# First attention units loaded and ordered inside the first stage, keys reordered on GpSimd, loads on two queues

### What is the reference?

```
h = patches(x) @ W.T + b                       # [64, 36, 256]
n = layernorm(h)
Q, K, V = (n @ w + c for w, c in ((wq, bq), (wk, bk), (wv, bv)))
Q, K, V = (t.reshape(64 * 16, 36, 16) for t in (Q, K, V))
ctx = (softmax(Q @ K.T / sqrt(16)) @ V).reshape(64, 36, 256)
h = h + layernorm(ctx @ wo + bo + n) * gamma + beta
h = h + experts(layernorm(h))                  # 8 experts, 9 tokens of each image per expert
```

### Which lines change?

The loads of attention units 0 and 1 move from the last two units of the first stage to its units 5 and 7. In the first stage GpSimd now orders the keys of attention unit 0 after unit 7 and blocks them after units 8 and 9. TensorE computes the first two score groups ahead of the last unit's projection, VectorE clears the banks, orders the queries and does these groups' maximum and subtraction, and ScalarE their exponent, all in the first stage. In the attention stage GpSimd orders all keys, through one buffer; ScalarE issues the loads of Q and K; SyncE stores a unit's contexts before it loads the next values. The loops of SyncE and GpSimd over the first stage are unrolled. The functions of the softmax move outward with the same bodies and are left out below; so are `exponent` and `scores`, which only gain the engine and `Kbd` as arguments.

```diff
-        Kc = [sb(stage, f"Kc{k}", [P, HEADS * N]) for k in range(2)]
+        Kc = sb(stage, "Kc", [P, HEADS * N])
         SC, PT, PV = bank_pair, bank[6:8], bank[4:6]
+        mx = [sb(stage, f"mx{k}", [ROWS, 2, AB]) for k in range(2)]
+        pr = [sb(stage, f"probs{k}", [ROWS, 2, AB, N]) for k in range(2)]
...
-        def order_keys(eng, copy, i, par, uses):
-            eng.wait_ge(s_q_in[par], uses * 2 * 16)
-            if not (isinstance(i, int) and i < 2):
-                eng.wait_ge(s_Kbd, (i - 1) * 4)
-            copy(Kc[par][:].rearrange("p (t j) -> p t j", j=HEADS),
-                 kst[par][:].rearrange("p j t -> p t j")).then_inc(s_Kc, 1)
+        def order_keys(pool, i, par, uses):
+            pool.wait_ge(s_q_in[par], uses * 2 * 16)
+            if not (isinstance(i, int) and i == 0):
+                pool.wait_ge(s_Kbd, i * 4)
+            part_waits(pool)
+            nc.gpsimd.tensor_copy(Kc[:].rearrange("p (t j) -> p t j", j=HEADS),
+                                  kst[par][:].rearrange("p j t -> p t j")).then_inc(s_Kc, 1)
...
-        def block_keys(Kbd, par, quarters=range(4)):
+        def block_keys(pool, Kbd, i, quarters=range(4)):
+            pool.wait_ge(s_Kc, i + 1)
             mask = mk[:, M_M8:M_M8 + AB].unsqueeze(1).unsqueeze(3).to_broadcast([P, 4, AB, N])
-            kg = Kc[par][:].rearrange("p (g k) -> p g k", k=N)
+            kg = Kc[:].rearrange("p (g k) -> p g k", k=N)
             for q in quarters:
                 nc.gpsimd.tensor_tensor(Kbd[:, 4 * q:4 * q + 4], mask,
                                         kg[:, 4 * q:4 * q + 4, :].unsqueeze(2).to_broadcast([P, 4, AB, N]),
                                         ALU.mult).then_inc(s_Kbd, 1)
...
                             store_projected(sp, i - 1)
-                        if isinstance(i, int) and i >= NU - 2:
-                            k = i - (NU - 2)
+                        if i in (5, 7):
+                            k = (i - 5) // 2
                             sp.wait_ge(s_qkst, 64 * 3)
                             sp.wait_ge(s_vst, 16 * 3)
                             sp.wait_ge(s_one, 2)
                             load_qk(sp, k, k)
                             load_v(sp, k, k)
-                    over_units(sp, body)
+                    for i in range(NU):
+                        body(i, i % 2, i // 2 + 1)
...
                         nc.gpsimd.tensor_tensor(x1b[:, bass.ds(i * 2, 2), :], x1s[:], two(bo_bc), ALU.add).then_inc(s_x1b, 1)
-                    over_units(pool, body)
-                    pool.wait_ge(s_Kc, 1)
-                    block_keys(Kbd0, 0, (0, 1))
+                    for i in range(NU):
+                        body(i, i % 2, i // 2 + 1)
+                        if i == NU - 4:
+                            order_keys(pool, 0, 0, 1)
+                        if i in (NU - 3, NU - 2):
+                            block_keys(pool, Kbd0, 0, (0, 1) if i == NU - 3 else (2, 3))
...
                     over_units(pe, body)
+                    pe.wait_ge(s_zb, 4)
+                    scores(pe, Kbd0, 0, 0, 0)
+                    scores(pe, Kbd0, 0, 0, 1)
                     turn_normed(NU - 1)
                     project(NU - 1)
...
                     copy_normed(NU - 1)
+                    exponent(act, 0, 0, 0)
                     queries_keys(NU - 1)
+                    exponent(act, 0, 0, 1)
...
                     def body(i, par, uses):
                         if not (last_unit(i) or isinstance(i, int) and i == 0):
                             regroup(i + 1, 1 - par, uses + par)
+                        if last_unit(i):
+                            order_queries(dve, nc.vector.tensor_copy, 0, 0, 1)
+                            for k in range(4):
+                                nc.vector.memset(bank[k][:], 0.0).then_inc(s_zb, 1)
                         dve.wait_ge(s_hP, i + 1)
                         dve.wait_ge(s_hb, i)
                         dve.wait_ge(s_x1, i)
...
                     over_units(dve, body)
                     low_normed(NU - 1)
-                    order_keys(dve, nc.vector.tensor_copy, 0, 0, 1)
-                    order_queries(dve, nc.vector.tensor_copy, 0, 0, 1)
-                    dve.wait_ge(s_pTl, NU * 3)
+                    find_max(dve, 0, 0, 0)
+                    subtract_max(dve, 0, 0, 0)
+                    find_max(dve, 0, 0, 1)
+                    subtract_max(dve, 0, 0, 1)
                     copy_values(NU - 1)
                     dve.wait_ge(s_vc, NU)
-                    for k in range(6):
-                        fill = 1.0 if k in (4, 5) else 0.0
-                        nc.vector.memset(bank[k][:], fill).then_inc(s_zb, 1)
+                    for k in (4, 5):
+                        nc.vector.memset(bank[k][:], 1.0).then_inc(s_zb, 1)
...
                     def body(i, par, uses):
-                        if not (isinstance(i, int) and i >= AU - 2):
-                            sp.wait_ge(s_Kc, i + 1)
-                            sp.wait_ge(s_Qc, i + 1)
-                            if isinstance(i, int) and i == 0:
-                                sp.wait_ge(s_qkst, 64 * NU)
-                                sp.wait_ge(s_vst, 16 * NU)
-                            load_qk(sp, i + 2, par)
                         if isinstance(i, int) and i == 0:
                             return
+                        store_contexts(sp, i - 1, 1 - par)
                         if not (isinstance(i, int) and i == AU - 1):
+                            if isinstance(i, int) and i == 1:
+                                sp.wait_ge(s_vst, 16 * NU)
                             sp.wait_ge(s_PV, i * AQ)
                             part_waits(sp)
                             load_v(sp, i + 1, 1 - par)
-                        store_contexts(sp, i - 1, 1 - par)
                     over_units(sp, body, AU)
...
                     nc.gpsimd.memset(pad[:], 0.0).then_inc(s_pad, 1)
-                    block_keys(Kbd0, 0, (2, 3))
                     def body(i, par, uses):
                         if not (isinstance(i, int) and i == AU - 1):
-                            pool.wait_ge(s_Kc, i + 2)
+                            order_keys(pool, i + 1, 1 - par, uses + par)
                             if not (isinstance(i, int) and i == 0):
                                 pool.wait_ge(s_S, i * AQ)
-                            block_keys(Kbd[1 - par], 1 - par)
+                            block_keys(pool, Kbd[1 - par], i + 1)
                     over_units(pool, body, AU)
...
                     def body(i, par, uses):
+                        if not (isinstance(i, int) and i >= AU - 2):
+                            act.wait_ge(s_Kc, i + 1)
+                            act.wait_ge(s_Qc, i + 1)
+                            act.wait_ge(s_qkst, 64 * ((8 * i + 23) // UB + 1 if isinstance(i, int) and i < 2 else NU))
+                            part_waits(act)
+                            load_qk(act, i + 2, par)
                         for q in range(AQ):
                             nxt, nxt2 = pair(i, par, q + 1), pair(i, par, q + 2)
                             if nxt:
                                 copy_turned(*nxt)
                             if nxt2:
-                                exponent(*nxt2)
+                                exponent(act, *nxt2)
                             if isinstance(i, int) and i == 0 and q == 0:
-                                order_keys(act, copy, 1, 1, 1)
                                 order_queries(act, copy, 1, 1, 1)
                             if not (isinstance(i, int) and i >= AU - 2):
-                                if q == 1:
-                                    order_keys(act, copy, i + 2, par, uses + 1)
-                                if q == 2:
+                                if q == 3:
                                     order_queries(act, copy, i + 2, par, uses + 1)
-                    exponent(0, 0, 0)
-                    exponent(0, 0, 1)
                     copy_turned(0, 0, 0)
                     over_units(act, body, AU)
```

More of the change, by code:

```diff
@@ L225, in block_keys, with scores, scores_of, find_max @@
                                         ALU.mult).then_inc(s_Kbd, 1)
+        def scores(pe, Kbd, i, par, q):
+            n, b = i * AQ + q, q % 2
+            if q == 0:
+                pe.wait_ge(s_Qc, i + 1)
+            pe.wait_ge(s_Kbd, i * 4 + q + 1)
+            if not (isinstance(n, int) and n < 2):
+                pe.wait_ge(s_sub, n - 1)
+            for m in range(2):
+                for h in range(2):
+                    g = 4 * q + 2 * m + h
+                    last = nc.tensor.matmul(SC[b][64 * h:64 * h + N, m], Qc[par][:, g * N:(g + 1) * N],
+                                            Kbd[:, g].rearrange("p s k -> p (s k)"), start=True, stop=True)
+            last.then_inc(s_S, 1)
+        def scores_of(b):
+            return SC[b][0:ROWS].rearrange("p m (s k) -> p m s k", k=N)
```

(46 more changed lines are left out.)

### Where does the old version spend its time?

How to read it: one execution, slowest core, us unless ns; L and a number is a source line. 1 busy time by engine, 2 the same in 40 slices (tenths; PEclk the granted TensorE clock), 3 DMA queues, 4 the chain that set the end, 5 groups by cost and what they waited for, 6 DMA issues and landing times. The chain is left out here.

```text
span 629.3 us, 13144 instructions
## 1 busy us (share of the span) xinstructions
PE 538.8 (86%) x4392; PEld 471.7 (75%) x4392; DVE 448.5 (71%) x1070; ACT 251.9 (40%) x560; POOL 252.5 (40%) x235
## 2 busy tenths in 40 slices
PE   3589999984799885778888667999999999999897
PEld 2589989983366554566666547999999999999886
DVE  2678888863477665378899666876968769697343
ACT  2224435331377663024334325362533625335042
POOL 2033232443698780024434352544635446354000
PEclk9989999996799998689999768999999999999999
DMA  5508586779647776701110002304214042120044
GB/s 170 159 5 130 119 131 122 119 90 110 124 42 124 92 93 79 182 28 53 40 38 24 13 25 80 133 3 134 67 67 133 1 133 67 67 67 1 25 124 133
DMA packets 138848, 52.60 MB, mean 84 GB/s; under 512 B 111545, under 2 KB 133309, under 8 KB 138813
## 3 DMA queue, kind: packets, MB, share of 16 engines
q1 hardware_dynamic: 136304, 50.10, 38.2%
q10 hardware_dynamic: 2508, 2.05, 1.1%
HBM read 37.99 MB, written 14.14 MB: 83 GB/s over the span
## 5 line engine op out<-in xcount | busy, mean ns | idle before, releaser
L1259 POOL TENSOR_TENSOR w_lo<-w2s,w_hi 128x256 fp32r<-128x256 f32 x64 | 54.9, 858 | 98.5 <-ACT w_hi L1243 98.5
L1290 DVE TENSOR_TENSOR hidden_lo<-hidden,hidden_hi 128x288 fp32r<-128x288 f32 x128 | 83.8, 660 | 0.0
L1217 PE MATMUL bank<-xin_hi,w_hi 128*128 128x288 f32 x256 | 76.5, 299 | 3.7 <-DVE xin_lo L1277 3.7
L1230 PE MATMUL bank<-hidden_hi,w_hi 128*128 128x288 f32 x256 | 76.7, 300 | 1.9 <-POOL w_lo L1259 1.7
L1217 PE MATMUL bank<-xin_lo,w_hi 128*128 128x288 f32 x256 | 76.0, 297 | 0.0
L1217 PE MATMUL bank<-xin_hi,w_lo 128*128 128x288 f32 x256 | 75.9, 297 | 0.0
L1230 PE MATMUL bank<-hidden_hi,w_lo 128*128 128x288 f32 x256 | 75.4, 295 | 0.0
L1230 PE MATMUL bank<-hidden_lo,w_hi 128*128 128x288 f32 x256 | 75.4, 294 | 0.0
L223 POOL TENSOR_TENSOR Kbd<-mk,Kc 128x1152 f32<-128x1152 f32 x32 | 67.8, 2149 | 17.9 <-ACT Kc L663 15.5
L1249 ACT ACTIVATE hidden<-bank 128x288 f32<-128x288 f32 x128 | 52.8, 412 | 37.5 <-PE bank L1217 27.2
L1287 DVE CAST hidden_hi<-hidden 128x288 fp32r<-128x288 f32 x128 | 55.1, 431 | 12.3 <-ACT hidden L1249 11.4
(11 more groups left out here) (138 smaller groups left out, 1352.1 us busy)
## 6 DMA issues: line engine op xcount, KB each, us to landing
w1s<-in_L_ffn_w SPq DMA_DIRECT2D x8, 1024.0 KB, 4.9
w2s<-in_L_ffn_w SPq DMA_DIRECT2D x8, 1024.0 KB, 5.5
xraw<-in_x SPq DMA_DIRECT2D x30, 216.0 KB
v_scratch<-vs SPq DMA_DIRECT2D x11, 216.0 KB
q_scratch<-qs SPq DMA_DIRECT2D x22, 108.0 KB, 4.4
k_scratch<-ks SPq DMA_DIRECT2D x22, 108.0 KB, 6.2
cN<-c_scratch SPq DMA_DIRECT2D x11, 216.0 KB
qst<-q_scratch SPq DMA_DIRECT2D x8, 288.0 KB, 4.4
```

Of the source, the lines that this page charges most:

```text
L1217: last = nc.tensor.matmul(bank[j][:, 0:HS], w1p[a][:, k, m * P:(m + 1) * P], xp[b][:, k, n * HS:(n + 1) * HS], start=(k == 0 and (a, b) == ...
L1230: last = nc.tensor.matmul(bank[4 + 2 * f + n][:, 0:HS], w2p[a][:, m, f * P:(f + 1) * P], hp[b][:, m, n * HS:(n + 1) * HS], start=(m == 0 a ...
L1259: nc.gpsimd.tensor_tensor(w2p[1][:, m], w2s[:, m], w2p[0][:, m], ALU.subtract).then_inc(s_w2l, 1)
L1290: nc.vector.tensor_tensor(part_of(1, i - 1), hf[(i - 1) % 4][:], part_of(0, i - 1), ALU.subtract).then_inc(s_hl, 1)
```

### What were the times without the change?

| quantity | before |
|---|---|
| time, median of 3 | 635.51 us (632.28 to 642.07) |
| profiled execution, its own time | 631.72 us |
| its span in the trace | 629.3 us |
| TensorE busy | 538.8 us (86%) |
| VectorE busy | 448.5 us (71%) |
| GpSimd busy | 252.5 us (40%) |
| ScalarE busy | 251.9 us (40%) |
| TensorE busy from 150 to 160 us | 3.10 us of 10 |
| TensorE's granted clock there | 0.52 |
| TensorE busy from 180 to 190 us | 10.00 us of 10 |
| TensorE busy from 210 to 220 us | 7.67 us of 10 |

### Did it help?

Slower: a run takes 1.5% more time than it did.

| quantity | before | after |
|---|---|---|
| time, median of 10 | 634.21 us (631.97 to 642.07) | 642.80 us (641.21 to 646.78) |
| ratio, 95% interval | | 1.0152 (1.0121 to 1.0182) |
| profiled execution, its own time | 631.72 us | 647.2 us |
| its span in the trace | 629.3 us | 644.4 us |
| unit 1 of the first stage to unit 10 (GpSimd's power, `rs`) | 91.06 us | 108.80 us |

The kernel is 1.5% slower. The profiled execution of the changed kernel is its longest on record, so that the two traces lie 15.1 us apart and the medians 8.6 us. Part of that excess lies in attention: four kernels of the experiments that have the same attention code took 90.5 to 93.0 us for it, where this trace has 95.1 us. So attention as a whole was about as long as before, and the loss lies in the first stage.

A forecast was written before the change was run, and what follows sets the result against it. The prediction took GpSimd, at 9.9 us per unit, to limit attention. With the seam three us earlier, the last values would end near 233 us instead of 249.2 us, about 15 us saved: 620 us, between 612 and 632.

The forecast's parts named there:

- about 2 us of stall where the loads squeeze the pixel loads and stores: First stage: the value loads moved to units 5 and 7 delay pixel loads and stores by only about 2 us.
- the stores first: Attention: context stores go ahead in a queue helped by ScalarE's, against 11.6 us lost before to stores that landed late.
- the opening of attention: Start of attention: two score groups already done with softmax, about 4 us; second unit's keys no longer waiting, 4 to 5 us more.
- the seam: Between first stage and attention: only the last projection holds it, so it comes at about 153.5 us, three us earlier.
- GpSimd's pace: Attention: GpSimd becomes the limit, four blocks of 2.15 us and a copy of 1.3 us, 9.9 us per unit.
- The forecast of attention: Attention: GpSimd's last block at about 223 us, last values ending near 233 us instead of 249.2 us.
- The rival: Early loads delay units 5 to 8 by 5 us or more each, ScalarE's issues stop its copies; about 640 us, no own chance.
- the 15 us that the forecast summed: Whole kernel: total gain of about 15 us, from an earlier seam and a shorter attention.

### Why was the prediction wrong?

It said 620 us (612 to 632), faster by over 2% with a chance of 0.58. Measured was 642.8 us, 1.5% slower. **The main cause is what stands in front in SyncE's queue, in two places: in the first stage, loads that nobody needs yet stand ahead of pixels that are needed at once (15.46 us of waits); in attention, stores of contexts stand ahead of values that are needed at once (11.7 us of waits).** The first made the kernel slower; the second took away the gain that attention was to bring. Both were seen in part and mis-sized or misread.

The step that failed first was "about 2 us of stall where the loads squeeze the pixel loads and stores". The prediction names no row for this term. What was not read is how early a pixel load is issued. The timeline of the kernel before shows it:

```profile
92.83 2.67 SPq L281 DMA_DIRECT2D xraw<-in_x  x3
...
101.87 1.82 DVE L454 COPY xr<-xraw 108x1536 f32<-108x1536 f32 x1 [0.44 <-DMA xraw<-in_x]
```

This load is issued 9.0 us before its copy starts, and the copy still waits 0.44 us for it: there is no slack at all, although the buffer is doubled, because SyncE issues the next pixels only after it has waited for a unit's projections and issued their stores. Changed, the same load is issued at 101.75 us, 8.9 us later (8.2 us, counted from the unit before), behind 9.3 us of attention loads (92.49 to 101.75 us), and the copy waits 8.32 us. Unit 1 to unit 10, the last of the first stage, takes 108.80 instead of 91.06 us: the term of 2 us measured 17.7 us. That most of it is the loads' place was shown by moving them alone in the kernel before: the same two waits, 7.94 and 6.58 us, 14.3 of the 17.7 us, and 2.1% slower (1.0206, interval 1.0135 to 1.0277). The other 3.4 us were not isolated. That the larger part of the waits is the time in the queue and not the value loads' bytes was shown by loads of one row instead of 36: the eight loads still held the queue for 5.03 us (7.73 us with all rows), and the waits were still 5.4 and 5.5 us. Order alone does not cure it: with two pixel loads put ahead of the moved loads, the next pixel load was 6.12 us late, and the kernel stood at 1.0118 of the time before, not clear of the changed kernel's 1.0152. How the rest divides between queue and DMA engines was not settled: spread over six units on SyncE's queue the kernel stood at 1.0022 of the time before, on ScalarE's queue at 1.0004, with overlapping intervals.

The wait of 0.44 us was dearer than it looks. A copy that comes that much late finds an addition of GpSimd's already running, and in the rows below it takes 1.78 instead of 0.95 us. The two units whose pixels were there in time took 10.08 and 9.78 us, the six others in mid stage 10.7 to 10.8 us:

```profile
112.15 0.95 DVE L454 COPY xr<-xraw 108x1536 f32<-108x1536 f32 x1
...
122.09 1.28 POOL L325 TENSOR_TENSOR x1b<-x1s,rowb 108x512 f32<-108x512 f32 x1 [0.55 <-DVE x1s L528]
...
122.40 1.78 DVE L454 COPY xr<-xraw 108x1536 f32<-108x1536 f32 x1 [0.40 <-DMA xraw<-in_x]
```

The Trainium skill, in "DMA: Bandwidth & Descriptors", section "Issuing engines are not separate DMA queues", says that issuing from several engines saves only the sequencer's time to initiate a DMA. The runs agree in that ScalarE's queue in place of SyncE's changed the time by less than the noise; and they show that this time can matter, with 5.03 us for eight loads of 1 KB.

The second step that failed was to count "the stores first" among the helps. It did what it was for: VectorE's wait for context stores fell from 11.7 to 1.4 us. But that wait was mostly off the path, and the store went ahead of values that TensorE needs: in the changed kernel the first value load that attention issues came 4.7 us after the unit's last value product (1.3 us until the store could start, over 3 us for its issue); with the values ahead of the store it came 0.1 us after it. With the values put back ahead of the store, attention took 82.2 us instead of 95.1 us (90.5 to 93.0 us in four other kernels with the store first), and the kernel fell from 1.0152 to 1.0049 of the time before; the context waits came back at 13.0 us, and only 3.1 us of them reached TensorE. With the pixel loads put ahead of the attention loads as well, it came to 0.9977 (0.9945 to 1.0009): level with the kernel before, not better.

A third step, the opening of attention, was nearly right: two score groups done early ("about 4 us") and earlier keys ("4 to 5 us more"). From the first matmul of the stage to the fourth value product the kernel before took 20.9 us (156.91 to 177.83), the profiled execution of the changed kernel 16.7 us (169.61 to 186.30), and five of the eight other kernels with the same opening 13.8 to 13.9 us: a gain of 4.2 us here and 7 us there, of the 8 or 9. In both cases TensorE waited 1.82 us for ScalarE to order the second unit's queries. The difference goes with TensorE's clock. After TensorE had stood for 2.98 us at the change of stages, its granted clock in the changed kernel was 0.50, the lower of its two levels (1.2 GHz), from 170 to 174 us; the first two score groups of the stage took 2.14 us each, as against 1.15 us in mid stage. With the values ahead of the store only one group took that long, and the clock was back at 1.00 some 4 us into the stage. From the fourth product to the end the changed kernel then lost 7.1 us (78.4 instead of 71.3 us), to the late values.

What was right: the seam. From unit 10 to attention the time fell by 5.95 us (20.03 to 14.08), where the forecast had counted on about five (three, after paying two for the stall). And GpSimd's pace: its key copy was estimated at 1.3 us and took 1.22 us, and with the values ahead of the store its period is the 9.9 us of the forecast, almost without a gap. The forecast of attention (79.5 us from seam to end) is near the 82.2 us that the right order gives.

The rival was in the text: "the early loads of values hold up the stores and pixel loads ... for 5 us or more each", at 640 us. Its first half happened, in two units; its second half, that ScalarE's issues stop its copies, was not tested alone. The rival had no chance of its own: 640 us, like the 1.5% measured, lies within the 2% that were given 0.37, and only what lies beyond had 0.05. The waits for pixels before were only 0.4 to 0.6 us each, but a wait of that size in nearly every unit marks a load that is just in time, not one with room.

The sums close: +17.7 us in the units of the first stage, -5.95 us at its end, -4.2 us in the opening and +7.1 us in the rest of attention give +14.7 us, of the 15.1 us between the two traces. The medians are only 8.6 us apart, as this execution is a slow one: four other kernels with the same attention code took 2 to 5 us less for attention, and the one with the same first stage 1.6 us less for that.

A third cost was hidden under the first. GpSimd's key blocks in the first stage shut out VectorE's copy of the pixels: where the pixels came early enough, that copy took 5.47 us instead of 0.96 us. With the loads spread on ScalarE's queue, the values ahead of the store, and the blocks one unit later, the kernel took 627.04 us, 0.9849 of the time before (0.9761 to 0.9937). How much of this the blocks' place brought is not isolated, as the other two edits were not run without it. So of the 15 us that the forecast summed some 10 us are there with these three places changed (the interval says 4 to 15 us); that kernel's first stage still takes 113.4 us, 2.2 us more than before, with pixel waits of 1.2 to 2.7 us per unit that remain.

### What carries over to other kernels?

Before work is moved ahead in a queue, read for every transfer behind it how long before its use it is issued: a small wait in each round of a loop means that there is no slack, and what is put ahead of it in the same queue is paid nearly in full (8.2 us here cost 7.9 us more of wait). Within a queue, order by when the data is needed; a store that frees a buffer late comes after a load that an engine on the path waits for. And when a large cost has been removed without the full gain, look for durations that grew, not only for waits: a copy more than five times as long is a stall that no wait shows.

### What did the runs show of the hardware?

- VectorE's copy within the on-chip memory (108x1536) did not run beside GpSimd's instructions: begun while GpSimd's addition ran, it ended 0.81 us after the two products that followed at once, 5.47 us instead of 0.96 us. In the run with the pixel load put first the same copy took 5.39 us beside the same 4.23 us of products. In the kernel before, too, the copies that came under the addition took 1.67 to 1.82 us, and the one at 122.40 us ended 0.81 us after it. The Trainium skill, in "SBUF — State Buffer", section "Who interferes with whom", describes this as an exclusive lock on a port pair shared by the two engines, held for the whole instruction. The traces agree that one engine waits for the whole of the other's instruction (they show no port), and add that the waiting copy was let in neither after the addition nor between the two products.
- Eight loads of 1 KB each (one row of sixteen heads) held SyncE's queue for 5.03 us, eight loads of 36 KB for 7.73 us, and the latter, put behind a pixel load, for 11.01 us. In attention, in the kernel before, eight of 36 KB took 3.93 us at the least. So what a load holds the queue for is set neither by its bytes alone nor by the count of loads alone; what sets it was not tested.
- In the changed kernel TensorE's granted clock was 0.50, the lower of its two levels (1.2 GHz), from 108 to 116 us. It had stood idle for 7.82 us, to 111.48 us, through the first wait for pixels; the twelve transposes behind this wait took 2.39 us instead of 1.30 us.
